# Attention values of groups two to four made in three parts of 92 rows, two groups in advance, and placed by transfers on chip

**Profile.** How to read it: one execution, slowest core, us unless ns; L and a number is a source line. 1 busy time by engine, 2 the same in 40 slices (tenths; PEclk the granted TensorE clock), 3 DMA queues, 4 the chain that set the end, 5 groups by cost and what they waited for, 6 DMA issues and landing times.

```text
span 319.5 us, 6648 instructions
## 1 busy us (share of the span) xinstructions
PE 296.8 (93%) x2040; PEld 269.0 (84%) x2041; DVE 159.5 (50%) x399; ACT 143.6 (45%) x323; POOL 210.7 (66%) x176
## 2 busy tenths in 40 slices
PE   8998799898989997979999999999999999999970
PEld 6776798777989997958999999998999988999870
DVE  3897888987548996522423223333233332242320
ACT  3696233759686444525333434333343333433400
POOL 3686183479850026789888988988988897255531
PEclk9999979999999999999999999999999999999996
DMA  7987113015633235765542652652455332324441
GB/s 248 306 155 281 32 51 132 24 52 170 222 118 115 96 94 162 215 245 167 181 142 67 204 178 41 191 181 54 143 165 164 49 63 35 49 33 49 51 49 17
DMA packets 21990, 39.90 MB, mean 125 GB/s; under 512 B 2978, under 2 KB 18292, under 8 KB 19668
## 3 DMA queue, kind: packets, MB, share of 16 engines
q0 software_dynamic: 7456, 25.43, 29.2%
q1 hardware_dynamic: 14228, 14.03, 14.3%
q10 hardware_dynamic: 288, 0.20, 0.3%
HBM read 28.85 MB, written 6.93 MB: 112 GB/s over the span
## 4 chain that ended last, share of the span: by engine, by line
POOL 32%; issue 15%; PE 14%; DVE 14%; DMA 12%; ACT 6%; POOLq 3%; another core or an unknown queue 0%; DVEq 0%; ACTq 0%
POOL ring L469 15%; DMA out_tokens<-xy_all,dest 11%; POOL ring L468 7%; POOL xy_all L629 5%; POOL out_tokens L639 4%; PE ps L940 3%; POOLq L636 2%; PE ps L911 2%; POOL stage L458 2%; DVE hid L1471 2%; DVE ps L1345 2%; DVE qk L1344 2%; PE ps L1050 2%; PE ps L1051 1%; PE ps L1052 1%
## 5 line engine op out<-in xcount | busy, mean ns | idle before, releaser
L469 POOL TENSOR_TENSOR ring<-stage,ring 128x512 fp32r<-128x512 f32 (+2 forms) x30 | 76.1, 2538 | 2.5
L1666 DVE TENSOR_TENSOR hgT<-ps,hgT 128x512 fp32r<-128x512 f32 x50 | 32.3, 686 | 72.6 <-ACT hgT L901 72.6
L1050 PE MATMUL ps<-ring,hgT 128*128 x200 | 58.4, 292 | 2.1 <-DVE xy_all L1672 1.5
L639 POOL DMA_INDIRECT out_tokens<-xy_all,dest x25 | 39.5, 1581 | 28.7 <-DMA out_tokens<-xy_all,dest 21.2
L1052 PE MATMUL ps<-ring,hgT 128*128 x200 | 56.4, 282 | 0.0
L1051 PE MATMUL ps<-ring,hgT 128*128 x200 | 56.3, 282 | 0.0
L893 ACT ACTIVATE hg<-ps 128x512 f32<-128x512 f32 x50 | 29.9, 598 | 47.4 <-PE ps L1052 47.4
L629 POOL DMA_INDIRECT xy_all<-normalized_tokens,dest x25 | 25.2, 1007 | 31.5 <-DVE dest L1615 24.2
L1050 PE MATMUL ps<-ring,xgT 128*128 x100 | 41.0, 410 | 1.1 <-issue 0.6
L1050 PEld LDWEIGHTS ps<-ring,hgT 128*128 128x128 f32 x200 | 37.7, 188 | 2.5 <-issue 2.5
L1052 PE MATMUL ps<-ring,xgT 128*128 x100 | 39.5, 395 | 0.0
(11 more groups left out here) (209 smaller groups left out, 590.1 us busy)
## 6 DMA issues: line engine op xcount, KB each, us to landing
stage<-in_w_up POOLq DMA_DIRECT2D x9, 1024.0 KB
stage<-in_w_dn POOLq DMA_DIRECT2D x9, 1024.0 KB
xg<-xy_all SPq DMA_DIRECT2D x25, 128.0 KB
xp<-in_patches SPq DMA_DIRECT2D x4, 384.0 KB, 7.4
normalized_tokens<-hn SPq DMA_DIRECT2D x4, 276.0 KB
residual_tokens<-h SPq DMA_DIRECT2D x4, 276.0 KB
ring<-in_tok_w SPq DMA_DIRECT2D x1, 768.0 KB, 5.9
base<-residual_tokens SPq DMA_DIRECT2D x3, 256.0 KB, 2.7
```

The source lines that it names most:

```text
L469: return nc.gpsimd.tensor_tensor(lo, stage[:, part, c0:c1], hi.bitcast(F32), ALU.subtract)
L639: pool.indirect_dma_start(out, bass.IndirectOffsetOnAxis(ap=dest[:, t:t + 1].bitcast(U32), axis=0), xy_all[:, t, :], None, compute_op=ALU. ...
L1050: nc.tensor.matmul(o, a[0], b[0], start=n == 0, stop=False)
L1666: v.tensor_tensor(hgT[:, c, 1, 4 * half:4 * half + 4, :], ps[:, turned_bank + half, :].rearrange("p (k t) -> p k t", k=4), hgT[:, c, 0, 4 ...
```

**Starting point.**

| what | before |
|---|---|
| median of 3 runs | 323.05 us (322.09 to 323.15) |
| profiled execution, its own time | 321.71 us |
| span of the profile | 319.5 us |
| TensorE matmuls busy | 296.8 us (93%) |
| VectorE busy | 159.5 us (50%) |
| ScalarE busy | 143.6 us (45%) |
| GpSimd busy | 210.7 us (66%) |
| mean granted TensorE clock | 0.985 |

**Reference program.**

```python
h = jnp.concatenate([h, txt], axis=1)                      # (16, 69, 256)
h = h + attn(_layernorm(h), wq, wk, wv)
h = h + ffn(_layernorm(h), ...)                            # one shared expert, two of eight routed ones
# attn(x, wq, wk, wv):
q, k, v = x @ wq.T, x @ wk.T, x @ wv.T
scores = einsum('bqd,bkd->bqk', rotate(q), rotate(k)) / sqrt(d)
return einsum('bqk,bkd->bqd', softmax(scores), v)
```

**Patch.** The first group's values are made as before (with the sequences in the order 0, 1, 2, 3). The values of groups 1, 2 and 3 (counted from 0) are made in three parts of 92 consecutive token rows, 18 matmuls in place of 24. ScalarE copies them, in two instructions in place of one, to `vrows`, and six transfers for each group, issued by SP, place their rows in the layout by sequences that the product needs. Values of group 1 are made ahead of the scores of group 0, those of group g + 2 in the loop's turn g; a further buffer `vv2` holds those of group 2. Group 1's third part goes to PSUM bank 0.

```diff
@@ tiles, in memory that other tiles share
+        vv2 = sb("vv2", [SEQ, GB, D], where=spare)
+        vrows = sb("vrows", [VROWS, 2, VTILES, D], where=thirds)
...
+        def third_bank(g, j):
+            return 6 if j < 2 else 0 if g == 1 else 7
+        def values_of(g):
+            return vv2[:, :, :] if g == 2 else vv[:, g % 2 if g < 2 else 0, :, :]
...
@@ sync
-            for i in range(1, NPT):
+            def place_values(g):
+                sp.wait_ge(a_vs, g + 1)
+                if g == 3:
+                    sp.wait_ge(a_pv, 1)
+                for j, row, b, key, n in V_PIECES:
+                    sp.dma_start(values_of(g)[key:key + n, b, :], vrows[row:row + n, g % 2, j, :]).then_inc(v_in[g], 16)
+            for i in range(1, NPT - 1):
                 place_images(i)
+            place_values(1)
+            place_images(NPT - 1)
+            place_values(2)
...
-            for g in range(2):
-                keep_normed(g)
-                keep_base(g)
+            keep_normed(0)
+            place_values(3)
+            keep_base(0)
+            keep_normed(1)
+            keep_base(1)
+            sp.wait_ge(a_pv, 3)
@@ scalar
             def attention_values(g):
                 act.wait_ge(a_v, g + 1)
-                if g >= 2:
-                    act.wait_ge(a_pv, g - 1)
-                nc.scalar.activation(vv[:, g % 2, :, :].rearrange("p (a b) d -> p a (b d)", a=2),
-                                     ps[0:SEQ, 6:8, :], ACT.Copy).then_inc(a_vs, 1)
+                if g == 0:
...
+                else:
+                    if g == 3:
+                        act.wait_ge(v_in[1], 16 * len(V_PIECES))
+                    nc.scalar.activation(vrows[:, g % 2, 2, :], ps[0:VROWS, third_bank(g, 2), 0:D], ACT.Copy)
+                    nc.scalar.activation(vrows[:, g % 2, 0:2, :].rearrange("p j d -> p (j d)"), ps[0:VROWS, third_bank(g, 0), :],
+                                         ACT.Copy).then_inc(a_vs, 1)
...
             attention_copy(7)
+            attention_values(1)
             attention_norm(4)
...
-                attention_values(g + 1)
+                if g + 2 < NG:
+                    attention_values(g + 2)
@@ tensor
+                if k == NTURN - 1:
+                    te.wait_ge(a_vs, 2)
...
             def attention_v(g):
...
+                else:
+                    te.wait_ge(a_vs, g)
+                    te.wait_ge(a_low, NG + LAST_TILE[g] + 1)
+                    if g >= 2:
+                        te.wait_ge(a_exp, g - 1)
+                    for j in (2, 0, 1):
+                        if g >= 2 and j == 0:
+                            te.wait_ge(a_pTs, g - 1)
+                        rows = slice(GT * g + VROWS * j, GT * g + VROWS * (j + 1))
+                        last = split_product(ps[0:VROWS, third_bank(g, j), D * (j % 2):D * (j % 2 + 1)],
+                                             [([hT_n[:, v, c, rows] for v in range(2)],
+                                               [wv2[:, v, c, :] for v in range(2)]) for c in range(KD)])
...
             def attention_scores(g):
                 te.wait_ge(a_rope, g + 1)
-                te.wait_ge(a_vs, g + 1)
+                te.wait_ge(a_vs, min(g + 2, NG) if g else 1)
...
             def attention_out(g):
                 te.wait_ge(a_pTs, g + 1)
+                if g >= 1:
+                    te.wait_ge(v_in[g], 16 * len(V_PIECES))
...
             attention_v(0)
             attention_transposes(7)
+            attention_v(1)
             attention_scores(0)
...
                 attention_probs(g)
-                attention_v(g + 1)
+                if g + 2 < NG:
+                    attention_v(g + 2)
                 attention_out(g)
```

More of the change, by code:

```diff
@@ L36 @@
 GT = GB * SEQ
+VTILES = 3
+VROWS = GT // VTILES
 SIDE_SCALE = 1.0 / 4.0
@@ L154, in fusion_layer @@
         sb("gap2", [P, 152], where=before_y)
+        spare = ExitStack()
+        vv2 = sb("vv2", [SEQ, GB, D], where=spare)
+        spare.close()
         base = sb("base", [P, NT, D], where=before_y)
@@ L192, in fusion_layer @@
         sb("slots12", [P, 4 * EW], where=early)
+        thirds = ExitStack()
+        vrows = sb("vrows", [VROWS, 2, VTILES, D], where=thirds)
+        thirds.close()
         in_lane = sb("in_lane", [P, 2 * NT, P], F32R, where=early)
@@ L238, in fusion_layer @@
         img_in = [sem(f"img_in{i}") for i in range(NPT)]
+        v_in = [sem(f"v_in{g}") for g in range(NG)]
         a_stats, a_rstd, a_normed, a_tr, a_hT = (sem(n) for n in ("a_stats", "a_rstd", "a_normed", "a_tr", "a_hT"))
@@ L267, in fusion_layer @@
         base_out, rows_free = sem("base_out"), sem("rows_free")
+        V_PIECES, at = [], 0
+        while at < GT:
+            n = min(VROWS - at % VROWS, SEQ - at % SEQ)
+            V_PIECES.append((at // VROWS, at % VROWS, at // SEQ, at % SEQ, n))
+            at += n
+        def third_bank(g, j):
+            return 6 if j < 2 else 0 if g == 1 else 7
+        def values_of(g):
+            return vv2[:, :, :] if g == 2 else vv[:, g % 2 if g < 2 else 0, :, :]
         def parts_of(i):
@@ L735, in attention_values @@
                 act.wait_ge(a_v, g + 1)
-                if g >= 2:
-                    act.wait_ge(a_pv, g - 1)
-                nc.scalar.activation(vv[:, g % 2, :, :].rearrange("p (a b) d -> p a (b d)", a=2),
-                                     ps[0:SEQ, 6:8, :], ACT.Copy).then_inc(a_vs, 1)
+                if g == 0:
+                    nc.scalar.activation(vv[:, 0, :, :].rearrange("p (a b) d -> p a (b d)", a=2),
+                                         ps[0:SEQ, 6:8, :], ACT.Copy).then_inc(a_vs, 1)
+                else:
[4 more added lines that the diff above has]
+                                         ACT.Copy).then_inc(a_vs, 1)
             def attention_exp(g):
@@ L987, in attention_v @@
                     te.wait_ge(a_w, 3)
[L988 to L995, removed]
+                    for b in range(GB):
+                        last = split_product(ps[0:SEQ, 6 + b // 2, D * (b % 2):D * (b % 2 + 1)],
+                                             [([hT_n[:, v, c, SEQ * b:SEQ * (b + 1)] for v in range(2)],
+                                               [wv2[:, v, c, :] for v in range(2)]) for c in range(KD)])
[10 more added lines that the diff above has]
+                                             [([hT_n[:, v, c, rows] for v in range(2)],
+                                               [wv2[:, v, c, :] for v in range(2)]) for c in range(KD)])
                 last.then_inc(a_v, 1)
@@ L1020, in attention_out @@
                     last = nc.tensor.matmul(ps[0:SEQ, b // 2, D * (b % 2):D * (b % 2 + 1)], prT[:, b, :],
-                                            vv[:, g % 2, b, :], start=True, stop=True)
+                                            values_of(g)[:, b, :], start=True, stop=True)
                 last.then_inc(a_pv, 1)
```

**Forecast.** Between 38 and 80 us no single engine was taken as the bound, but a chain over VectorE, TensorE and ScalarE. Start -0.15, group 1 -0.1, group 2 -0.1 sum to -0.35 us: 322.7, likeliest 322.8, range 321.6 to 324.4.

**Effect.** New time over old: 1.0103, so slower.

| what | before | after |
|---|---|---|
| median of 19 runs each | 322.22 us (319.83 to 326.60) | 326.05 us (322.18 to 329.26) |
| ratio of after to before | | 1.0103, 95% interval 1.0072 to 1.0133 |
| profiled execution, its own time | 321.71 us | 327.56 us |
| span of the profile | 319.5 us | 325.5 us |
| mean granted TensorE clock | 0.985 | 0.979 |

The change costs about 3.3 us (1.03% of 322.2). The ratio compares the fast runs of both kernels alone, and so it isn't the quotient of the two medians. The profiled execution of after is 1.5 us above its median, so sizes are also read from a second profile of the same kernel (span 323.0 us), taken with the experiments.

What follows compares the result with a forecast made beforehand.

Steps and rivals of the forecast that it cites:

- the worst case: Transposes at 70.86 us: 2.5 to 3 us of TensorE idle time halve the clock for 3 us; 324.6 us, slower side 0.27.
- the transfers that place the values: Transfers of value rows: said to land 10 us or more before their use, with no cost given.
- The scores of group 0: Start of the stretch: scores behind the values of group 1, starting near 40.75 us in place of 39.66, 1.1 us later.
- the clock stayed full from 41.0 to 43.8: Queries and keys behind the first scores: clock expected full in place of 0.50, giving back about 1.3 us.
- the transposes at 70.4 us: Group 2: transposes still wait for the norm at 70.86 us, no values are made, -0.1 us there.
- Later stages shift by the sum: All stages behind the attention groups: said to move by the summed terms, -0.35 us, to 322.7 us.

**Why the prediction was wrong.**

It forecast 322.8 us, next to no change, with 324.6 as the worst case. Measured was a ratio of 1.0103 (1.0072 to 1.0133), 3.3 us slower.

**The main cause is a step that was never priced.** The prediction said of the transfers that place the values only that they land 10 us or more before their use, and put their cost at nothing. Nobody did wait for them: the last transfer of each group was issued 11 to 13 us ahead of the product that reads it. But it did not ask what stands behind them. Six transfers of 276 KB in all, issued from 60.7 us on for group 3, go ahead of the stores of the residual rows on SyncE's queue. The second of these stores then landed at 90.9 us in place of 83.6, the last at 119.6 (117.0 in a second profile, whose span is 323.0 us) in place of 110.1. ScalarE, which before the change came to its wait for the last store 1.3 us after the landing, stood still for 7.1 us (4.4 in the second profile) ahead of the first expert weights, and with it VectorE and the first gather of token rows for the experts, which started at 123.94 us (121.41) in place of 117.06.

Two runs show it. With the values of group 3 made by sequences, as before, and copied straight to their place without transfers, the ratio was 1.0042 (1.0003 to 1.0081) where the changed kernel had 1.0114 (1.0071 to 1.0158), and the wait was gone (that run also took back a second idle time, 1.20 us at 60 us, behind which the clock fell in some profiles, though not in the two of the changed kernel). With six transfers that nobody needs added to the kernel before, it rose to 1.0075 (1.0032 to 1.0118) at a full clock, with a wait of 5.4 us. Both put the transfers at about 0.7% of 322 us, 2.3 us, with about half a per cent either way.

Why so little data does so much is seen from 62 to 70 us. Busy time of the kernel before, then of the changed one, the last three columns being the clock, the share of the 16 DMA engines and GB/s:

```profile
62.00:70.00 8.00, 8.00 (x68) 7.44 (x66) 6.79 (x16) 4.55 (x16) 4.96 (x6) 1.00 0.20 67
```

```profile
62.00:70.00 8.00, 5.32 (x37) 4.28 (x35) 7.00 (x17) 4.74 (x16) 4.97 (x6) 0.98 0.20 62
```

SyncE's transfers move 62 to 67 GB/s on a fifth of the engines with and without the six, so that 276 KB more take about 4.5 us more (an estimate, 276 KB at 62 GB/s), as long as a store of that size. The issue of the second residual store, at 74.3 us in both kernels, took 3.7 us in place of 0.23. The Trainium skill, page "DMA: Bandwidth & Descriptors", section "Why a DMA increments its semaphore by 16 and not by 1", states that a transfer runs on the largest number of engines up to 16 that divides the slowest dimension of both its sides; by an estimate from that, 69 rows would take 3 of 16, a share of 0.19, and pieces of 46 and 23 rows 2 and 1. The 0.20 of both kernels is near the first. That the late second store then meets a 1 MB load of expert weights, issued at 81.3 us, which it had half escaped before (issued at 80.9, the store landed at 83.6), fits the times, but was not tested by itself.

**The clock.** That the idle time left by the values would halve the clock at 70 us was in the prediction, but as the worst case and not as the likeliest. It came in every profile with that idle time: 0.50 from 70 to 76 us behind 2.58 us in both profiles of the changed kernel, 0.54 behind 2.57 us in the run that makes group 3's values without transfers. Its size was also put too low: the forecast had half rate for 3 us, and the clock was at half rate for about 6 us. In the run without the wait it can be read alone: the product of group 3 started 1.77 us later than before, and the first gather 1.67 us later.

**What held.** The scores of group 0 were forecast for 40.75 us and started at 40.72; the clock stayed full from 41.0 to 43.8; and the transposes at 70.4 us came 0.48 us earlier, where 0.25 to 0.35 had been forecast. But the gain is not sure to be the change's own. The fall at 41 us does not come in every execution of the old order: in the run with six transfers added it stayed away, and the transposes came at 69.18 us, 1.7 us ahead of the kernel before. "Later stages shift by the sum" failed, since the stores decided when ScalarE could go on.

**The two causes overlap.** In each of the four profiles in which ScalarE waits (two of the changed kernel, the one with 18 filling matmuls, the one with six transfers added), the first gather starts 4.3 us behind the copy that the last store releases (117.11 and 121.41 us in the profile of 323.0 us); without a wait it is 5.7 us behind (111.36 and 117.06 before). So in the changed kernel the landing of the last store alone sets the gather, and what the low clock costs ahead of it disappears in ScalarE's wait. Had ScalarE not waited in that profile, it would have come to the copy at 112.7 and the gather at about 118.4, an estimate by these 5.7 us: 1.3 us late by the clock, in place of the 4.35 measured. Cure the transfers, and about 3 us come back; cure the clock alone, and by this account nothing does.

The one measurement against this is the run with 18 filling matmuls ahead of the transposes, which kept the clock full from 70 to 76 us: its ratio was 1.0046 (1.0009 to 1.0083) where the changed kernel had 1.0114, though ScalarE still waited 5.7 us and the gather started at 122.36. The difference has about 0.6% either way, nearly its own size, and the profile doesn't show where it comes from, so that what the clock costs as long as the transfers stay is open. The two cures, measured one at a time, give back 0.7% each, more together than the 1.14% that were lost; they are not terms of a sum.

The twelve transfers of groups 1 and 2 were not tested alone. As the kernel that keeps them loses no more at the gather than at the product of group 3 (1.67 us against 1.77), nothing points to them.

**What to carry to other kernels.**

A transfer is priced at its queue, not at its use: look up who comes behind it on the same issuing engine, what that one's landing releases, and how much room was left there (here 1.3 us). Pieces of 69, 46 and 23 rows moved at a fifth of the engines here, so that 276 KB on chip took the queue as long as a store of the same size. A wait also hides what is lost ahead of it: losses that end in one wait are not added up. And where work is taken from a busy TensorE without shortening the chain, the hole is not free: where the trace shows a fall of the clock behind an idle time, a larger idle time elsewhere should be counted with its fall in the likeliest case.

**What was unexpected of the hardware.**

- Issuing a residual store of 276 KB on SyncE took 0.23 us in the kernel before, and 3.3 to 7.2 us for the second and third of them where six transfers had been put ahead of the stores (3.7 and 7.2, 5.3 and 6.2 in the two profiles of the changed kernel, 3.3 and 6.7 in the kernel before with six more). The stall holds up everything that SyncE does next.
- The same idle time had different consequences. Up to the transposes at 60 us five profiles have the same order, with 1.19 or 1.20 us of idle time: the clock stayed full in both of the changed kernel, and fell in the one with the filling (0.50 from 62 to 65 us) and in both that leave out group 3's transfers but keep its old values (0.69 and 0.58). Where it fell, the next product came 1.3 to 1.5 us later (67.21 to 67.36 us against 65.86). The 1.94 us ahead of the first scores did the same: 0.50 from 41.0 to 43.8 us in the profile of the kernel before, 1.00 in that with six transfers added. The Trainium skill, page "TensorE: Matmul & The Clock Gate", section "Part 1: The HAM clock gate", states that the point at which the clock rises to full varies from run to run of one kernel. The rows agree (in two of these profiles the matmuls were at the full rate again from 63.7 and 64.4 us) and go further: whether it falls at all varies too.
- Part of the spread of the runs may come from there: in seventeen runs of the kernel before, the fastest took 321.03 us at a mean clock of 0.989 and the slowest 326.27 at 0.973. At which places the clock fell in them no profile shows.
